# A decoder layer on one core: one stage for q, k, v, the cross-attention matrices and the first maxima

## The chip, the cores and the metric

The kernel runs on one core of a Trainium2 chip. The metric is the device time of one execution in microseconds. The kernel before takes 1764.04 us (median of 3 runs, 1760.83 to 1765.93).

## What is computed

Four sequences of 1024 tokens with 256 channels pass through one decoder layer with a layer norm after each part: self-attention with rotary positions (16 heads of 16), cross-attention over 77 context rows (16 heads of 64), and a feed-forward part with quantised weights and activations and a depthwise convolution.

```python
qkv = x @ qkv_w.T + qkv_b                      # then 16 heads of 16
q, k = apply_rotary(q, cos, sin), apply_rotary(k, cos, sin)
out = softmax(q k^T * D**-0.5) v               # then out @ proj_w.T + proj_b
x = layernorm(x + out)
q = x @ Wq; k = context @ Wk; v = context @ Wv # 16 heads of 64
x = layernorm(x + softmax(q k^T / 8) v @ Wo + bo)
h = bit_linear(x, w1); h = silu(depthwise_conv1d(h)); x = layernorm(x + bit_linear(h, w2))
```

Where `bit_linear` rounds weights to -1, 0, 1 by the mean of their magnitudes, and activations to 8 bits by the row's maximum.

## The kernel before

`build` calls four stages in turn; each is a block in which the five engines run their own lists and meet at the end.

`cross_matrices` makes, once per batch, the products Wq k^T (`cross_qk`, 256 x 1232) and v Wo (`cross_vo`, 1232 x 256), so that the token layers need no q or v of their own. k and v come from 32 matmuls per weight pair (L754); heads are laid out with zeros between them in `k_spread` and `v_spread`, multiplied on the full array (L772, L783) and copied out by ScalarE (L803, L805) and VectorE (L852). VectorE also sums and rounds the two FFN weights (L822 to L839).

`attention_inputs` makes q, k and v in 16 tiles (4 batches of 4 tiles m). For each tile TensorE projects 128 channels of q or k for 1024 tokens (L196) and V of 256 tokens (L205). ScalarE adds the bias (L241) and issues two DMAs that swap neighbouring rows (L245, L246). GpSimd multiplies by the cosines (L279), VectorE by the sines (L289) and adds (L295). The rotated value is split into three bf16 parts: ScalarE rounds (L252, L256), VectorE takes the rests (L302, L312). VectorE adds v's bias (L307). SyncE stores V (L161) and the parts (L166), and loads xT of batches 2 and 3 (L180) behind each of the first two batches. After batch 1 it loads the q and k of group 0 with 24 DMAs (`load_qk`, L77 and L79). In the last batch VectorE takes 32 of the 64 first maxima after tile 2 and 32 after tile 3 (L320), from scores of 512 columns (L218).

`self_attention` runs over 16 groups (batch, 4 heads). While a group's scores are exponentiated, the maxima of the next are taken in 32 pairs (L501, L577), so that the next group's q and k must be in memory. At its start SyncE loads groups 1 and 2; the slots q[0..3], k[0..3] rotate. `token_layers` does projection, cross-attention and feed-forward; it reads `cross_qk` and `cross_vo` (L978, L983) and uses vo in L1068.

Every list is written out by hand, in order; semaphores are waited for in that order, so an instruction that waits holds all behind it on its engine.

## Time and profile before

| | |
|---|---|
| median of the runs | 1764.04 us |
| the profiled execution | 1772.46 us |
| its span, first to last instruction | 1770.5 us |
| granted TensorE clock, mean of the span | 0.892 |
| TensorE busy | 1430.0 us (81%) |
| VectorE busy | 1306.5 us (74%) |
| ScalarE busy | 911.8 us (51%) |
| GpSimd busy | 433.7 us (24%) |

The profile is of one execution. Names: PE is TensorE's matmuls and PEld its weight loads, DVE is VectorE, ACT ScalarE, POOL GpSimd, SP SyncE; a q behind a name (SPq, ACTq) marks issues of DMAs. L12 is line 12 of the kernel. An f32 matmul shows as two instructions. In a timeline a row is the start, the duration and, in brackets, the idle time ahead of it and what ended it. The granted clock (PEclk) is a share of 2.4 GHz, so 0.5 is 1.2 GHz.

### The profile page before, as it was taken

The page shows a single profiled execution, that of the slowest core. Times are in us where ns is not written, and L with a number is a line of the kernel's source. Part 1 is how long each engine was busy: PE and PEld are TensorE (multiplying, and loading weights), DVE is VectorE, ACT ScalarE, POOL GpSimd, SP SyncE. Part 2 cuts the span into 40 slices and gives each one's busy share as a digit, 9 for nine tenths or more (in the row PEclk, how much of TensorE's full clock was granted, in tenths as well). Part 3 has the DMA queues.
Part 4 walks back from the last instruction along what each step waited for, and adds up shares of the span by engine and source line. Part 5 has one row for each costly group of instructions (what it writes and reads, how often), then busy time and mean ns, then how long its engine had stood idle before and what let it go on. Part 6 is the DMA issues. An engine that isn't in the chain of part 4 may idle for free. (4 is left out here: it accounts for less than half of the span.)

```text
span 1770.5 us, 23598 instructions
## 1 busy us (share of the span) xinstructions
PE 1430.0 (81%) x6826; PEld 637.2 (36%) x6826; DVE 1306.5 (74%) x1775; ACT 911.8 (51%) x1472; POOL 433.7 (24%) x360
## 2 busy tenths in 40 slices
PE   5977575899989998999999977887767876877523
PEld 4844220122212221222222224665545555545402
DVE  3346587688878886888888725769877986887666
ACT  1223211577767775777777751237613751573170
POOL 2032211000000000000000003426473547446355
PEclk9988765899999998999999998999888988988756
DMA  7446732322222221122220122040004001100000
GB/s 228 203 160 232 222 135 63 100 58 55 56 57 53 56 55 49 39 57 55 56 80 13 45 88 73 0 130 1 1 29 126 0 0 38 44 1 0 16 8 24
DMA packets 98330, 119.80 MB, mean 68 GB/s; under 512 B 17120, under 2 KB 75424, under 8 KB 96160
## 3 DMA queue, kind: packets, MB, share of 16 engines
q1 hardware_dynamic: 95648, 109.95, 20.7%
q10 hardware_dynamic: 2560, 8.39, 1.2%
q8 instruction: 57, 0.93, 0.2%
q14 instruction: 65, 0.53, 0.1%
HBM read 69.46 MB, written 40.17 MB: 62 GB/s over the span
## 5 line engine op out<-in xcount | busy, mean ns | idle before, releaser
L577 DVE TENSOR_REDUCE halves<-self_for_max 128x2 f32<-128x1024 f32 x480 | 565.8, 1220 | 111.4 <-PE self_for_max L501 110.7
L635 ACT ACTIVATE self_probs<-self_scores 128x512 f32<-128x512 f32 x1024 | 530.7, 605 | 213.9 <-PE self_scores L513 209.8
L527 PE MATMUL self_acc<-self_probs,self_v 128*32 128x512 f32 x2048 | 281.8, 615 | 2.4 <-issue 1.4
L513 PE MATMUL self_scores<-self_q,self_k 112*128 112x512 bf16 x768 | 238.4, 386 | 8.7 <-ACT self_probs L635 4.0
L1068 PE MATMUL tok_y_ps<-tok_vo,tok_pT 128*128 128x256 f32 x640 | 163.4, 416 | 32.0 <-DVE tok_rp L1342 30.1
L501 PE MATMUL self_for_max<-self_k,self_q 48*128 48x512 bf16 x768 | 151.9, 392 | 15.3 <-DMA self_k<-parts 11.7
L563 POOL TENSOR_TENSOR x<-x,proj_b 128x2048 f32<-128x2048 f32 x1 | 4.5, 4523 | 630.4 <-DMA x<-in_x 630.4
L1068 PEld LDWEIGHTS tok_y_ps<-tok_vo,tok_pT 128*128 128x128 f32 x640 | 133.7, 212 | 64.7 <-DVE tok_rp L1342 27.3
L1025 PE MATMUL tok_s_ps<-tok_qk,tok_rT 128*128 128x462 f32 (+1 forms) x384 | 142.6, 522 | 5.4 <-DVE tok_e L1366 3.3
L501 PEld LDWEIGHTS self_for_max<-self_k,self_q 48*128 48x128 bf16 x768 | 37.0, 93 | 264.7 <-issue 239.6
L1054 PE MATMUL tok_t_ps<-ident,tok_e 128*128 128x128 f32 x320 | 56.4, 318 | 85.6 <-POOL tok_e L1270 57.4
L1184 ACT COPY tok_pT<-tok_t_ps 128x512 f32<-128x512 f32 (+1 forms) x96 | 46.4, 514 | 149.9 <-PE tok_t_ps L1054 148.7
L513 PEld LDWEIGHTS self_scores<-self_q,self_k 112*128 112x128 bf16 x768 | 58.8, 97 | 137.9 <-ACT self_probs L635 76.8
L1276 POOL TENSOR_TENSOR tok_cv<-tok_side,tok_cv 128x1024 f32<-128x1024 f32 x32 | 79.6, 2488 | 93.0 <-ACT tok_side L1195 92.7
L513 PE MATMUL self_scores<-q,k 112*128 112x512 bf16 x256 | 84.2, 407 | 17.7 <-ACT self_probs L635 9.0
L1025 PEld LDWEIGHTS tok_s_ps<-tok_qk,tok_rT 128*128 128x128 f32 x384 | 74.0, 195 | 67.0 <-issue 59.4
L1270 POOL TENSOR_TENSOR tok_e<-tok_e,tok_csum 128x1232 f32<-128x1232 f32 x32 | 78.4, 2451 | 64.3 <-DVE tok_csum L1376 64.3
L1304 POOL TENSOR_TENSOR tok_g<-tok_g,tok_rows 128x2048 f32<-128x2048 f32 x16 | 74.3, 4668 | 16.6 <-ACT tok_rows L1210 16.6
L1054 PEld LDWEIGHTS tok_t_ps<-ident,tok_e 128*128 128x128 f32 x320 | 40.4, 159 | 104.4 <-issue 42.2
L1191 ACT ACTIVATE tok_cv<-tok_hs,conv_b,tok_taps_dq 128x1024 f32<-128x1024 f32 x32 | 39.5, 1235 | 53.7 <-DVE tok_hs L1410 53.4
L279 POOL TENSOR_TENSOR qkv_by_cos<-qkv_plain,x 128x1024 f32<-128x1024 f32 x16 | 42.3, 2643 | 97.8 <-ACT qkv_plain L241 97.8
L527 PEld LDWEIGHTS self_acc<-self_probs,self_v 128*32 128x32 f32 x2048 | 41.0, 109 | 67.8 <-issue 60.5
(149 smaller groups left out, 1919.4 us busy)
## 6 DMA issues: line engine op xcount, KB each, us to landing
parts<-qkv_part SPq DMA_DIRECT2D x48, 256.0 KB, 2.5
self_q<-parts SPq DMA_DIRECT2D x144, 64.0 KB, 2.7
self_k<-parts SPq DMA_DIRECT2D x144, 64.0 KB, 2.4
qkv_swapped<-qkv_plain ACTq DMA_DIRECT2D x32, 256.0 KB, 2.4
values<-qkv_v_ext SPq DMA_DIRECT2D x32, 256.0 KB, 2.7
self_v<-values SPq DMA_DIRECT2D x16, 512.0 KB, 4.6
cross_vo<-cm_vo_out SPq DMA_DIRECT2D x4, 1280.0 KB, 4.5
tok_vo<-cross_vo SPq DMA_DIRECT2D x4, 1280.0 KB, 8.5
```

The costliest lines, as they stand in the source:

```text
L501: mm = nc.tensor.matmul(for_max[:, n % 2, odd], q[gl][rows, half, h, tile * P:(tile + 1) * P], k[gl][rows, h, keys * HALF:(keys + 1) * HAL ...
L513: nc.tensor.matmul(scores[:, (UNITS * gl + w) % 3], k[gl][0:KT_ROWS, h, tile * P:(tile + 1) * P], q[gl][0:KT_ROWS, half, h], start=True, s ...
L527: mm = nc.tensor.matmul(acc[VW * h:VW * (h + 1)], v[gl % 2][:, tile, h], probs[:, step % 2, h], start=(tile == 0), stop=(tile == 7), tile_ ...
L577: nc.vector.tensor_reduce(halves[:, half, first:first + 5:4, keys], for_max[:, n % 2], AX.X, ALU.max).then_inc(max_taken, 1)
L635: nc.scalar.activation(probs[:, step % 2, h], scores[:, (UNITS * gl + w) % 3], ACT.Exp, scale=float(D) ** -0.5).then_inc(exp_done, 1)
L1025: mm = nc.tensor.matmul(s_ps[:, j, 0:n], rT[:, c, k * P:(k + 1) * P], qk[:, c, BH * S * j:BH * S * j + n], start=(c == 0), stop=(c == CC - 1))
L1054: mm = nc.tensor.transpose(t_ps[:, chunk % 2, j % 4 * P:(j % 4 + 1) * P], e[:, k % 2, j * P:(j + 1) * P], ident[:])
L1068: mm = nc.tensor.matmul(y_ps[:], pT[:, k % 2, j], vo[:, j], start=(j == 0), stop=(j == JT - 1))
L1184: nc.scalar.copy(pT[:, k % 2, 4 * chunk:4 * chunk + n].rearrange("p j n -> p (j n)"), t_ps[:, chunk % 2, 0:n * P]).then_inc(s["pT_taken"], 1)
L1270: nc.gpsimd.tensor_tensor(heads, heads, csum[:, k % 2].unsqueeze(2).to_broadcast([P, H, S]), ALU.mult).then_inc(s["pn_done"], 1)
L1276: nc.gpsimd.tensor_tensor(cv[:, m % 2], side[:], cv[:, m % 2], ALU.add).then_inc(s["c2_done"], 1)
L1304: nc.gpsimd.tensor_tensor(g[part], g[part], rows[:, part[2]].unsqueeze(1).to_broadcast([P, FT // 2, HALF]), ALU.mult).then_inc(s["u_done"], 1)
```

## The change

`cross_matrices` only names its outputs; its work moves into `attention_inputs`, which is written out without loops. In the 16 tiles the rotation is all VectorE's (cosines, sines in place, sum) and is done one tile ahead; `rot` and `rest` have two buffers; ScalarE adds biases three tiles ahead and copies V out of PSUM without its bias; GpSimd has no product. v's bias goes through the output projection once and is added to `proj_b`. The input loads are reordered: first what tile 0 needs. After the tiles come 32 steps: VectorE reduces pairs of maxima (2 x 512 columns), and beside each TensorE makes a part of the cross matrices: steps 0 to 7 keys and values of a chunk, steps 8 to 15 two query products each, steps 16 to 31 two value products each, every product as two matmuls on 64 rows, one per head, all copied out by ScalarE. Keys and values lie in the memory of the parts, the outputs in `plain` and `swapped`. `cross_vo` becomes `cross_rows`, [4, 1232, 256], loaded with two DMAs, and the last chunk of L1068 takes 80 rows. Group 1's q and k are loaded into the memory of `num` and `inv` before self-attention; `projT` and `proj_b` are loaded in this stage; the loads of batch 0's heads get a wait on `scores_done`. The weights are summed before the maxima and rounded after them.

```diff
+def slot_views(u):
+
+    q = u["num"][:].rearrange("p c l -> p (c l)").bitcast(BF16).rearrange("p (a h l) -> p a h l", a=2, h=HG)
+    k = u["inv"][:].rearrange("p c l -> p (c l)").bitcast(BF16).rearrange("p (h l) -> p h l", h=HG)
+    return q, k
...
+        of_parts = part[:].rearrange("p w m l -> p (w m l)").bitcast(F32)
+        kvT = of_parts[:, 0:2 * HC * NB * S].rearrange("p (w c n) -> p w c n", w=2, c=HC)
+        of_plain = plain[:].rearrange("p m l -> p (m l)")
+        QUAD = 4 * S
+        qk_out = of_plain[:, 0:2 * NB * QUAD].rearrange("p (s b n) -> p s b n", s=2, b=NB)
+        vo_out = swapped[:].rearrange("p m l -> p (m l)").rearrange("p (s h n) -> p s h n", s=2, h=HC)
...
+            load(w[:], by_chunk(t["qkv_wT"]), w_in)
+            load(xT[0][:], by_chunk(t["xT"][0]), x_in[0])
+            load(qk_bias[:], t["qk_b"], w_in)
+            load(cos, t["cos"], tables_in)
+            load(sin, t["sin"], tables_in)
+            load(xT[1][:], by_chunk(t["xT"][1]), x_in[1])
+            load(ctxT[:], by_chunk(t["ctxT"], CK), small_in)
+            load(wk[:], by_chunk(t["wk"], CK), small_in)
+            load(wv[:], by_chunk(t["wv"], CK), small_in)
+            load(w_raw[:, 0].rearrange("p (c n) -> p c n", c=CC), by_chunk(t["w1T"]), ffn_in)
+            load(w_raw[:, 1].rearrange("p (c n) -> p c n", c=FT), by_chunk(t["w2T"]), ffn_in)
+            load(wqT[:], by_chunk(t["wqT"]), products_in)
+            load(wo[:], by_chunk(t["wo"]), products_in)
...
+                sp.wait_ge(v_ext_done, n + 1)
+                for e in range(2):
+                    sp.dma_start(t["values"][b, :, 2 * m + e].rearrange("g p x -> p g x"),
+                                 v_ext[:, n % 2, e].rearrange("p (g h) x -> p g (h x)", g=NG)).then_inc(v_out[n % 2], 16)
+
+                sp.wait_ge(tile_done, n + 1)
+                for which in range(3):
+                    sp.dma_start(t["parts"][m // 2, b, which, m % 2 * P:(m % 2 + 1) * P, :],
+                                 part[:, which, m]).then_inc(parts_out[m], 16)
+                if m == 3 and b + 2 < NB:
+
+                    sp.wait_ge(v_done, n + 1)
+                    load(xT[b][:], by_chunk(t["xT"][b + 2]), x_in[b])
+                if n == 6:
...
+            sp.wait_ge(gaps_done, 4)
+            load_qk(sp, t, q1, k1, 0, 1, next_in)
+
+            for st in range(2 * HG):
+                half, quad = st // 4, st % 4
+
+                sp.wait_ge(cross_taken, KV + 2 * (st + 1))
+                sp.dma_start(t["cross_qk"][:, :, half, quad * QUAD:(quad + 1) * QUAD].rearrange("b p n -> p b n"),
+                             qk_out[:, st % 2]).then_inc(qk_stored[st % 2], 16)
+            for st in range(2 * NB):
+                b, first = st // 2, st % 2 * HC
+
+                sp.wait_ge(cross_taken, KV + QK + 4 * (st + 1))
+                sp.dma_start(t["cross_rows"][b, first * S:(first + HC) * S].rearrange("(h s) n -> s h n", s=S),
+                             vo_out[0:S, st % 2]).then_inc(vo_stored[st % 2], 16)
...
+                if n >= 2:
+                    pe.wait_ge(plain_done, n - 1)
...
+                if n >= 2:
+                    pe.wait_ge(v_ext_done, n - 1)
...
+            def query_products(n):
+
+                half, c = n // HC, n % HC
+                free_bank(KV + n)
+                bank = cross_bank(KV + n)
+                for odd in range(2):
+                    rows = slice(DX * odd, DX * (odd + 1))
+                    mm = nc.tensor.matmul(bank[:, odd, 0:NB * S], wqT[rows, c, half * P:(half + 1) * P], kvT[rows, 0, c],
+                                          start=True, stop=True)
+                mm.then_inc(cross_done, 1)
...
+                    mm = nc.tensor.matmul(bank[0:S, odd, 0:C], kvT[rows, 1, c, b * S:(b + 1) * S], wo[rows, c],
+                                          start=True, stop=True)
...
+                tile(n)
+            pe.wait_ge(small_in, 48)
+            for n in range(32):
+                if n < KV:
+                    keys_and_values(n)
+                max_pair(n)
+                if n == KV:
+                    pe.wait_ge(products_in, 32)
+                    pe.wait_ge(cross_taken, KV)
+                if KV <= n < 2 * KV:
+                    for e in range(2):
+                        query_products(2 * (n - KV) + e)
+                if n >= 2 * KV:
+                    for e in range(2):
+                        value_products(2 * (n - 2 * KV) + e)
+
+            pe.wait_ge(max_taken, 31)
+            pe.wait_ge(abs_done, 2)
+            nc.tensor.matmul(for_max[:, 0, 0, 0:2], ones[:], abs_sum[:], start=True, stop=True).then_inc(total_done, 1)
+            pe.wait_ge(projection_in, 80)
+            for c in range(CC):
+                mm = nc.tensor.matmul(for_max[:, 0, 1, 0:C], v_column[:, c:c + 1].to_broadcast([P, P]), u["projT"][:, c],
+                                      start=(c == 0), stop=(c == CC - 1))
+            mm.then_inc(bias_done, 1)
...
+                if n >= 4:
+                    act.wait_ge(rot_done, n - 3)
...
+            def take_values(n):
+                act.wait_ge(v_done, n + 1)
+                if n == 0:
+                    act.wait_ge(ones_done, 1)
+                if n >= 2:
+                    act.wait_ge(v_out[n % 2], 32 * (n // 2))
+                nc.scalar.copy(v_ext[:, n % 2, :, :, 0:D],
+                               v_ps[:, n % 2].rearrange("p e (h d) -> p e h d", d=D)).then_inc(v_ext_done, 1)
+
+            def take_keys_and_values(c):
+
+                if c == 0:
+                    for one in parts_out:
+                        act.wait_ge(one, 48 * NB)
...
+            for n in range(3):
+                add_bias(n)
+            for n in range(TILES):
+                first_part(n)
+                take_values(n)
+                second_part(n)
+                if n + 3 < TILES:
+                    add_bias(n + 3)
+            for c in range(KV):
+                take_keys_and_values(c)
+            act.wait_ge(rot_done, TILES)
+            for n in range(QK):
+                take_query_products(n)
+            for n in range(VO):
+                take_value_products(n)
...
+            def rotate(n):
+                m = n % 4
+                if n == 0:
+                    dve.wait_ge(tables_in, 32)
+                if n >= 2:
+                    dve.wait_ge(rest_done, n - 1)
+                dve.wait_ge(plain_done, n + 1)
+                nc.vector.tensor_tensor(rot[:, n % 2], plain[:, m], cos, ALU.mult).then_inc(cos_done, 1)
+
+                dve.wait_ge(swap_in[m], 32 * (n // 4 + 1))
+                nc.vector.tensor_tensor(swapped[:, m], swapped[:, m], sin, ALU.mult).then_inc(sin_done, 1)
+                dve.wait_ge(cos_done, n + 1)
                 dve.wait_ge(sin_done, n + 1)
-                dve.wait_ge(cos_done, n + 1)
-                nc.vector.tensor_tensor(rot[:, m], by_cos[:, m], by_sin[:, m], ALU.add).then_inc(rot_done, 1)
-
-            def body(b, m):
-                n = 4 * b + m
-                begun(b, m, 1, by_sines)
+                nc.vector.tensor_tensor(rot[:, n % 2], rot[:, n % 2], swapped[:, m], ALU.add).then_inc(rot_done, 1)
...
+            rotate(0)
+            for n in range(TILES):
+                if n + 1 < TILES:
+                    rotate(n + 1)
+                first_rest(n)
+                if n >= 1:
+                    third_part(n - 1)
+            third_part(TILES - 1)
+            dve.wait_ge(ffn_in, 32)
+            for n in range(2):
+                sum_weights(n)
+            for n in range(32):
+                take_max(n)
+            round_weights()
+            dve.wait_ge(bias_done, 1)
+            nc.vector.tensor_tensor(u["proj_b"][:], for_max[:, 0, 1, 0:C], u["proj_b"][:], ALU.add).then_inc(bias_added, 1)
...
+                    sp.wait_ge(scores_done, UNITS * (NG * (NB - 1) + 2) + 1)
                     load_attention(sp, t, u, 0, projection_in)
...
-                sp.dma_start(vo[:], t["cross_vo"][b]).then_inc(s["vo_in"], 16)
+                full = (JT - 1) * P
+                sp.dma_start(vo[:, 0:JT - 1], t["cross_rows"][b, 0:full].rearrange("(j p) n -> p j n", p=P)
+                             ).then_inc(s["vo_in"], 16)
+                sp.dma_start(vo[0:J - full, JT - 1], t["cross_rows"][b, full:J]).then_inc(s["vo_in"], 16)
...
-                    wait(pe, "vo_in", 16 * (b + 1))
+                    wait(pe, "vo_in", 32 * (b + 1))
...
-                    mm = nc.tensor.matmul(y_ps[:], pT[:, k % 2, j], vo[:, j], start=(j == 0), stop=(j == JT - 1))
+                    rows = slice(0, min(P, J - j * P))
+                    mm = nc.tensor.matmul(y_ps[:], pT[rows, k % 2, j], vo[rows, j], start=(j == 0), stop=(j == JT - 1))
```

## Rows read from the trace of the kernel before

**Rows 1.** Windows: stretch, length, busy PE, PEld, DVE, ACT, POOL; clock, DMA share, GB/s.

```profile
0.00:93.00 93.00, 68.36 (x330) 58.43 (x330) 33.46 (x47) 20.24 (x33) 11.24 (x7) 0.95 0.60 219
93.00:242.00 149.00, 105.87 (x256) 58.91 (x256) 90.88 (x76) 47.90 (x46) 45.52 (x18) 0.80 0.61 202
242.00:293.00 51.00, 38.01 (x64) 6.38 (x64) 46.84 (x72) 2.63 (x3) 0.06 (x1) 0.53 0.18 59
```

**Rows 2.** Timeline, last maximum and self-attention's start: start, duration (us), engine, line.

```profile
292.25 0.19 DVE L324 TENSOR_REDUCE neg_max<-halves 128x16 f32<-128x32 f32 x1
...
316.48 0.61 PE L501 MATMUL self_for_max<-self_k,self_q 48*128 48x512 bf16 x2 [11.70 <-DMA self_k<-parts]
```

**Rows 3.** Timeline, first matmuls of all.

```profile
10.94 2.42 PE L754 MATMUL cm_qk_ps<-cm_ctxT,cm_wk 96*128 96x308 f32 x4 [10.94 <-DMA cm_wv<-in_wv]
```

**Rows 4.** Timeline of TensorE in the tiles: L196 projection, L205 V.

```profile
93.17 6.11 PE L196 MATMUL qkv_qk_ps<-num,wqkv 128*128 128x512 f32 x8 [6.31 <-SPq L154]
99.11 1.89 PE L205 MATMUL qkv_v_ps<-wqkv,num 128*128 128x256 f32 x8
100.84 3.60 PE L196 MATMUL qkv_qk_ps<-num,wqkv 128*128 128x512 f32 x8
...
112.66 3.78 PE L205 MATMUL qkv_v_ps<-wqkv,num 128*128 128x256 f32 x8 [3.07 <-DVE qkv_v_ext L307]
116.24 4.75 PE L196 MATMUL qkv_qk_ps<-num,wqkv 128*128 128x512 f32 x8
...
149.02 3.78 PE L205 MATMUL qkv_v_ps<-wqkv,inv 128*128 128x256 f32 x8 [5.79 <-DVE qkv_v_ext L307]
152.60 3.64 PE L196 MATMUL qkv_qk_ps<-inv,wqkv 128*128 128x512 f32 x8
```

**Rows 5.** Timeline of ScalarE: bias, two swap issues, parts of tiles.

```profile
121.02 1.11 ACT L241 ACTIVATE qkv_plain<-qkv_qk_ps,qk_bias 128x1024 f32<-128x1024 f32 x1 [7.01 <-PE qkv_qk_ps L196]
...
123.33 1.06 ACT L256 ACTIVATE qkv_part<-qkv_rest 128x1024 bf16<-128x1024 f32 x1 [1.20 <-issue]
124.30 1.04 ACT L252 ACTIVATE qkv_part<-qkv_by_cos 128x1024 bf16<-128x1024 f32 x1
```

**Rows 6.** Tile qkv_swapped: its transfers, 256 KB each.

```profile
DMA to landing us min/median/max: 2.2/2.4/6.9
```

**Rows 7.** Groups by line, 92 to 293 us: busy, mean ns, idle before.

```profile
L295 DVE TENSOR_TENSOR qkv_by_cos<-qkv_by_cos,qkv_by_sin 128x1024 f32<-128x1024 f32 x16 | 28.0, 1753 | 0.0
...
L302 DVE TENSOR_TENSOR qkv_rest<-qkv_by_cos,qkv_part 128x1024 f32<-128x1024 f32 x16 | 19.4, 1215 | 0.0
```

**Rows 8.** Groups by line: ScalarE's copies out of PSUM, 308 and 512 columns.

```profile
L791 ACT COPY cm_kT<-cm_qk_ps 128x308 f32<-128x308 f32 x8 | 3.3, 415 | 24.4 <-PE cm_qk_ps L754 24.4
...
L1184 ACT COPY tok_pT<-tok_t_ps 128x512 f32<-128x512 f32 (+1 forms) x96 | 46.4, 514 | 149.9 <-PE tok_t_ps L1054 148.7
```

**Rows 9.** Timeline: load of group 0, xT of batch 3, TensorE after it.

```profile
178.41 0.75 SPq L77 DMA_DIRECT2D q<-parts  x1
...
194.27 0.46 SPq L180 DMA_DIRECT2D inv<-in_xT  x1
...
201.80 6.41 PE L196 MATMUL qkv_qk_ps<-inv,wqkv 128*128 128x512 f32 x8 [9.73 <-DMA inv<-in_xT]
```

**Rows 10.** Groups by line: VectorE on the FFN weights, 28 to 60 us.

```profile
L822 DVE TENSOR_REDUCE cm_abs_sum<-cm_w_raw 128x1 f32<-128x2048 f32 x2 | 4.5, 2276 | 0.0
L832 DVE TENSOR_SCALAR cm_w_raw<-cm_w_raw,cm_w_scale 128x2048 f32<-128x2048 f32 x2 | 2.5, 1284 | 0.0
```

**Rows 11.** Timeline of TensorE in steady self-attention: L501 maxima, L513 scores.

```profile
600.68 0.39 PE L501 MATMUL self_for_max<-self_k,self_q 48*128 48x512 bf16 x2
601.00 0.61 PE L513 MATMUL self_scores<-self_q,self_k 112*128 112x512 bf16 x2
```

**Rows 12.** Transfers of two tensors: first cross_qk (1232 KB), then tok_vo (1280 KB).

```profile
DMA to landing us min/median/max: 4.4/4.8/5.4
...
DMA to landing us min/median/max: 5.6/8.5/9.4
```

More of the change, by code:

```diff
@@ new lines, in max_pair, with free_bank, keys_and_values @@
+                mm.then_inc(max_scores, 1)
+            def free_bank(r):
+                if r < 2:
+                    pe.wait_ge(v_ext_done, TILES)
+                else:
+                    pe.wait_ge(cross_taken, r - 1)
+            def keys_and_values(c):
+                free_bank(c)
+                bank = cross_bank(c)
+                for of_v, weights in enumerate((wk, wv)):
+                    for cc in range(2):
+                        mm = nc.tensor.matmul(bank[:, of_v, 0:NB * S], weights[:, cc, c * P:(c + 1) * P], ctxT[:, cc],
+                                              start=(cc == 0), stop=(cc == 1))
+                mm.then_inc(cross_done, 1)
@@ L313, in body @@
-                if isinstance(b, int) and m >= 2:
-                    for n in range(32 * (m - 2), 32 * (m - 1)):
-                        take_max(n)
+                nc.vector.tensor_tensor(part[:, 2, n % 4], rest[:, n % 2], part[:, 1, n % 4],
+                                        ALU.subtract).then_inc(tile_done, 1)
             def take_max(n):
-                half, key_half = n // 32, n % 2
+                half, pair, tile, keys = n // 16, n // 8 % 2, n // 2 % 4, n % 2
                 dve.wait_ge(max_scores, n + 1)
-                nc.vector.tensor_reduce(u["halves"][:, half, n // 2 % 16, key_half:key_half + 1], for_max[:, key_half], AX.X,
+                first = 8 * pair + tile
```

486 lines of the change are left out of this document (179 added, 307 removed).

## The prediction

> **What bounds the kernel now.** I read the busy times by stage first [rows 1]. There are four stretches: the cross matrices (0 to 93 us), the q, k, v tiles (93 to 242), the last tiles with the first maxima between them (242 to 293), and then self-attention and the token layers, which the change hardly touches. In the first 293 us no engine is full except in parts. From 242 to 293 VectorE is busy 46.84 of 51 us, while TensorE stands at a granted clock of 0.53 and ScalarE does 2.63 us of work. Self-attention then starts with a hole: TensorE sat idle 11.70 us until the q and k parts of group 1 had landed [rows 2]. The time lies at the front in chains, not in a full engine: a tile takes (242 - 93) / 16 = 9.3 us although VectorE has only 90.88 / 16 = 5.7 us of work for it. So I follow the new chains link by link. The clock of the new front runs from the span's start. Before, its last instruction ends at 292.25 + 0.19 = 292.44 [rows 2].
>
> **Start.** The inputs of tile 0 now come first: qkv_wT 768 KB and xT 1024 KB, 1792 KB. Before, 231 + 768 + 768 = 1767 KB came first, and TensorE started at 10.94 [rows 3]. I take 11.2. A first projection on a cold TensorE took 6.11 us [rows 4], so it ends at 17.3. ScalarE adds the bias and issues two swaps: 121.02 to 123.33 = 2.31 us per tile [rows 5]. The swap lands with 9.9 MB of input loads on the same DMA engines: 2.4 us is the median of all swaps, 6.9 the longest [rows 6]; I take 6.9, which gives 26. Two VectorE steps after it (1.22 each, [rows 7]) make rot(0) 28.5. ScalarE in the meantime has waited for projection 2: V0 1.73, projection 1 3.43 (3.60 less the tail of 0.17 that overlaps the next), V1 1.73, projection 2 3.43 end at 27.6; bias and issues at 29.95, first part 0.97, the copy of V0 about 0.55 (a 128x512 copy took 0.514, [rows 8]). So V0 is copied out at 31.45. If the swap waited behind all loads it would land near 36 and this point moves by 8 us.
>
> **The new loop of a tile.** VectorE has five 128x1024 steps of 1.22 us: 6.1 us. The by-cosine product leaves GpSimd, and with it should go what stretched VectorE's sum of the two products to a mean of 1.75 us where the same form elsewhere took 1.22 [rows 7]; v's bias leaves VectorE for the projection. But another chain is longer. V(n+2) on TensorE waits for ScalarE's copy of V(n) (wait_ge(v_ext_done, n-1) in tile n). Behind it in TensorE's queue stands projection n+3, for which ScalarE waits in add_bias(n+3), and behind that in ScalarE's queue stand two swap issues, first_part(n+1) and the copy of V(n+1), which frees V(n+3). One turn: V 1.73 (99.11 to 100.84), projection 3.60 and a signal 0.05, bias and issues 2.31, first part 0.97 (123.33 to 124.30), copy 0.55, signal 0.05: 9.25 us [rows 4, 5, 8]. TensorE idles 3.9 us of it, in one piece.
> Such gaps have cost clock in this trace: after an idle of 3.07 us V and the projection took 3.78 + 4.75 instead of 1.89 + 3.60, after 5.79 us 3.78 + 3.64 [rows 4]. That is 3.0 and 1.9 us more, V at 1.2 GHz throughout. I take 1.9, since the cold V alone costs that and the projection was cold in one case only: 11.1 us per turn; bounds 9.25 and 12.2. The Trainium skill, TensorE: Matmul & The Clock Gate, section Loop structure matters more than you think, says that a loop with a long wait between bursts keeps TensorE cold; this trace agrees with its V of 3.78 against 1.89 us.
> VectorE (6.1) and DMA are no bound at this pace: a tile moves 7 x 256 KB = 1.84 MB, and from 93 to 242 us the engines moved 202 GB/s at a share of 0.61, 331 when full [rows 1], so 5.5 us.
> V(13) is copied at 31.45 + 13 x 11.1 = 175.8. SyncE adds a stall: after the parts of tile 6 (near 112) it issues 24 loads of group 0, which took from 178.41 to the end of the ident load behind them, 15.4 us, and only then tile 7's stores (2.8) and the load of xT for batch 3, which took 7.5 us (194.27 to 201.80) [rows 9]. That is 112.4 + 15.4 + 2.8 + 7.5 = 138. Projection 12 would run at 131.5 + 3.6 = 135, so 3 us, and 1 for the clock: 179.8. The load for batch 2 lands near 87 and is in time. From the copy of V(13) the end of tile 15 is 11 us off: rest, third part, rotation of 15 (3.6), and six VectorE steps: 190.8. So the 16 tiles themselves get no faster, 179 us from start to end of which the first 20 are loads and ramp; the 93 us ahead of them go away.
>
> **Cross matrices beside the maxima.** Copying k and v waits for the last parts stored, since they lie in the same memory: some 4.7 us for issue and landing (a swap of the same 256 KB landed in 2.4 [rows 6], three stores are issued here), 195.5. VectorE sums the weights in between (2 x 2.28, [rows 10]) and is free at 195.3.
> Steps 0 to 7: four f32 matmuls of 308 columns, each 1.73 / 4 x 308 / 256 = 0.52 [rows 4], 2.07; one maxima pair: two 48-row matmuls ran together, 0.39 for x2, and took 0.32 until the next instruction (600.68 to 601.00); 0.213 is 512 columns at 2.4 GHz, so about 0.1 is the change of array shape [rows 11], and I take as much for the change back. 2.5 us a step; two steps are done ahead: 6 x 2.5 + 2.5 for a cold start = 17.5, then the last copy: 214.5.
> Steps 8 to 15: two queries products of 2 x 308 columns, 64 rows each. No row shows f32 on half the rows. They run together as the maxima pairs do, or one after the other: 1.03 or 2.05, with the maxima 1.35 or 2.4. ScalarE's two 616-column copies are between 0.514 (512) and 2 x 0.415 (308) each, about 0.67, 1.34 [rows 8]. Stores: two buffers; a store of 616 KB lands in 2.4 us (256 KB) to 4.8 (1232 KB) [rows 6, 12]; I take 3.6: (3.6 + 0.1 + 1.34) / 2 = 2.5 a step, 20 us: 234.5.
> Steps 16 to 31: 2 x 0.43 + 0.32 = 1.2 with pairs together, 2.1 without; two copies 1.03; stores (3.6 + 0.1 + 2.06) / 4 = 1.44. I take 1.7 for the handing over, 27 us: 261.5. VectorE's 32 maxima are twice as wide as the 64 before, which filled most of its 46.84 us [rows 1]: at most 1.4 each, 45 in all, wholly under these 66 us; if that cover went they would cost 45.
> The Trainium skill, TensorEngine Tiling (Array Packing), Theoretical Speedup, gives up to 2x for 64 rows; its Key Properties say that a change of mode drains the engine, which speaks against putting the maxima between full-height matmuls. The trace prices that change at 0.1 us.
> Tail: TensorE's sum 0.7, two small steps 0.33, six passes over the weights of at most 1.28, 7.7 [rows 10], the bias product 0.5: 270.7. Before, these passes lay in the first stage on the path too.
>
> **Sum.** The front ends at 270.7 instead of 292.4: 21.7 us saved. Group 1 is already in memory: 11.7 saved [rows 2]. At self-attention's start one load of 24 DMAs is left on SyncE instead of two; the second maxima rows are stored behind it, 27 us before they are wanted, so nothing. The added wait on scores_done before the loads of batch 0's heads is met when SyncE gets there, since the sums of group 2 were stored just before it. The two loads in place of one for vo: it took 5.6 to 9.4 us [rows 12] and TensorE never waited for it, so nothing; without that cover at most its own 9.4 a batch. The last chunk with 80 rows instead of 128 streams as many columns: nothing. Total 33.4 us. The profiled execution took 1772.46 (span 1770.5), so 1739.1 by it. The median of the runs, 1764.04, is 8.4 lower; the stages lie at the front, not where the two could differ, so I take the saving off the median: 1730.6.
>
> **Rivals.**
> A. TensorE keeps 2.4 GHz in the tiles. For it: the gap of 3.9 us is near the 3.07 that cost clock. 13 x 1.9 = 25 less, but the wait for batch 3's xT grows from 4 to 9: 20 less, 1711. Against: every gap of that kind cost clock before.
> B. The stores of the cross matrices pace the second half, the slower side. Place: two buffers of qk_out and vo_out, stored in packets of 1.2 and 1 KB instead of 10 KB. At the 9.4 us that the longest cross_vo transfer took [rows 12], a store step is (9.4 + 0.1 + 1.34) / 2 = 5.4, 8 x 5.4 = 43 instead of 20, and (9.4 + 0.1 + 2.06) / 2 x 8 = 46 instead of 27: 42 more, 1773. It decides from a landing of about 7.7 us on, where the 33 us are eaten. Against: 256 KB landed in 2.4 to 2.7.
> C. TensorE stays at 1.2 GHz through the maxima, as it did from 242 to 293 (0.53, [rows 1]): 12 us in steps 0 to 7, 8 and 10 in the others, 1761. Against: here it has 1.2 us of work in 1.7 to 2.5, there 0.2 in 0.7.
> D. The change does not do what it says for self-attention: something else holds group 1's maxima (values, rows of maxima). 11.7 more: 1742. The trace names only self_k.
>
> **How the numbers follow.** Forecast 0.60, A 0.15, B 0.07, C 0.06, D 0.12. The forecast's own range is 1715 to 1746 (turn 10.3 to 12, serial pairs +8, the first swap +8). A measurement tells 0.3%, 5.3 us: from 1758.7 to 1769.3 is no change. The range goes from 1705 (A, with quicker stores) to 1755: B and C, and the low tail of A, are left out, 0.17. Faster 0.88, same 0.06, slower 0.06.
>
> **What would show it.** In the changed profile: turns of ScalarE's bias step 11 us apart with TensorE idle 3.9 us before each V, waiting for ScalarE's copy; V at 3.7 us; the last third part near 191; neg_max and the weight passes ending near 271; no wait on self_k. Wrong would be: turns at 9.2 (A), ScalarE's copies waiting for the cross stores (B), a clock near 0.5 after 200 us (C), or a TensorE gap after the first scores (D).

## The result, and the profile after

The changed kernel takes 1738.88 us (median of 4 executions, 1735.08 to 1741.38) beside 1764.99 for the kernel before (1760.83 to 1768.11): a ratio of 0.985 (0.982 to 0.987), 26.1 us less. A second set of runs on another chip, below, gave 1736.07 against 1769.15, 33.1 us less. Forecast were 33.4 less, 1730.6. The two profiled executions, 1772.46 and 1735.08, are 37.4 apart, the one near the top of its kernel's executions and the other at the bottom; part of this is scatter between executions, which the last experiments go into.

| | before | after |
|---|---|---|
| span of the profiled execution | 1770.5 | 1733.3 |
| end of the front (the last instruction ahead of self-attention) | 292.44 | 273.86 |
| first scores of self-attention | 299.23 | 280.56 |
| granted TensorE clock, mean | 0.892 | 0.899 |

The windows of the profile after, by the stages of the new front (columns as in [rows 1]):

```profile
8.00:196.00 188.00, 121.81 (x263) 68.47 (x264) 94.18 (x81) 58.97 (x64) 3.54 (x2) 0.80 0.64 209
196.00:204.00 8.00, 6.79 (x16) 3.14 (x15) 6.47 (x4) 0.96 (x2) 0.00 (x0) 0.50 0.89 292
204.00:208.00 4.00, 4.00 (x10) 2.38 (x10) 0.00 (x0) 0.28 (x1) 0.00 (x0) 0.55 0.42 110
208.00:222.00 14.00, 13.73 (x56) 7.98 (x57) 6.82 (x6) 4.03 (x6) 0.00 (x0) 1.00 0.23 62
222.00:241.00 19.00, 14.81 (x90) 7.17 (x88) 11.57 (x11) 10.64 (x17) 0.00 (x0) 0.91 0.66 233
241.00:267.00 26.00, 21.52 (x156) 8.80 (x154) 19.66 (x19) 16.86 (x32) 0.00 (x0) 1.00 0.61 196
```

The tiles take 188 us with TensorE at work for 121.81 of them, the maxima with the cross matrices some 71 us. From 208 us on these run at 2.4 GHz for nearly all of the time, where [rows 1] had 0.53. TensorE in the tiles, where L285 is V and L276 the projection:

```profile
8.05 6.16 PE L276 MATMUL qkv_qk_ps<-num,wqkv 128*128 128x512 f32 x8 [8.05 <-DMA qk_bias<-in_qk_b]
...
51.51 3.78 PE L285 MATMUL qkv_v_ps<-wqkv,inv 128*128 128x256 f32 x8 [3.93 <-ACT qkv_v_ext L400]
55.09 4.75 PE L276 MATMUL qkv_qk_ps<-inv,wqkv 128*128 128x512 f32 x8
63.77 3.37 PE L285 MATMUL qkv_v_ps<-wqkv,inv 128*128 128x256 f32 x8 [3.93 <-ACT qkv_v_ext L400]
66.93 3.96 PE L276 MATMUL qkv_qk_ps<-inv,wqkv 128*128 128x512 f32 x8
```

These are the turns of the forecast: 3.93 us idle (forecast 3.9), ended by ScalarE's copy of V, and then V at 3.4 to 3.8 us instead of 1.89 [rows 4]. ScalarE in one turn, and at the end of the tiles (ACTq are the swap issues):

```profile
47.62 1.11 ACT L377 ACTIVATE qkv_plain<-qkv_qk_ps,qk_bias 128x1024 f32<-128x1024 f32 x1 [5.10 <-PE qkv_qk_ps L276]
48.76 0.47 ACTq L381 DMA_DIRECT2D qkv_swapped<-qkv_plain  x1
49.27 0.61 ACTq L382 DMA_DIRECT2D qkv_swapped<-qkv_plain  x1
49.93 1.06 ACT L388 ACTIVATE qkv_part<-qkv_rot 128x1024 bf16<-128x1024 f32 x1 [1.20 <-issue]
50.89 0.57 ACT L400 COPY qkv_v_ext<-qkv_v_ps 128x512 f32<-128x512 f32 x1
...
182.68 0.57 ACT L400 COPY qkv_v_ext<-qkv_v_ps 128x512 f32<-128x512 f32 x1
...
203.03 0.67 ACT L409 COPY qkv_part<-qkv_v_ps 128x616 f32<-128x616 f32 x1 [8.64 <-DMA parts<-qkv_part]
...
220.98 0.67 ACT L409 COPY qkv_part<-qkv_cross_ps 128x616 f32<-128x616 f32 x1 [1.92 <-PE qkv_cross_ps L317]
```

From 47.62 to the end of the copy at 51.46 are 3.84 us, the 2.31 + 0.97 + 0.55 of the forecast. 203.03 is where the last parts have landed, 220.98 the last copy of keys and values. The waits from 222 to 267 us (sum, number, longest) and the tail of the front:

```profile
ACT qkv_plain L418 <- DMA cross_qk<-qkv_plain: 7.0, 6, 1.8
ACT qkv_swapped L427 <- DMA cross_rows<-qkv_swapped: 6.0, 6, 1.7
```

```profile
266.25 2.48 DVE L515 TENSOR_SCALAR qkv_w_raw<-qkv_w_raw,qkv_w_scale 128x2048 f32<-128x2048 f32 x2
...
273.44 0.42 DVE L542 TENSOR_TENSOR proj_b<-qkv_qk_ps,proj_b 128x256 f32<-128x256 f32 x1
```

ScalarE waits 13 us for its two buffers to be stored, small beside the 45 us of these steps: the stores set their pace but far from rival B's price. And self-attention's start, where [rows 2] had the hole of 11.70 us:

```profile
284.14 1.94 PE L743 MATMUL self_acc<-self_probs,self_v 128*32 128x512 f32 x8 [0.20 <-DMA self_v<-values]
286.00 0.41 PE L717 MATMUL self_for_max<-inv,num 48*128 48x512 bf16 x2
286.35 0.61 PE L729 MATMUL self_scores<-q,k 112*128 112x512 bf16 x2
```

### The profile page after: what moved, and what is told of

Its sections match the earlier page's. It is cut to its first block and busy times, and to the rows that moved or that the text cites. A ratio compares the mean times of both kernels' runs of the same rounds, so it can differ in the third digit from the quotient of the medians.

```text
span 1733.3 us, 23049 instructions
## 1 busy us (share of the span) xinstructions
PE 1397.1 (81%) x6745; PEld 614.7 (35%) x6758; DVE 1279.1 (74%) x1707; ACT 933.7 (54%) x1512; POOL 382.5 (22%) x343
## 5 line engine op out<-in xcount | busy, mean ns | idle before, releaser
L743 PE MATMUL self_acc<-self_probs,self_v 128*32 128x512 f32 x2048 | 277.1, 613 | 0.9 <-ACT self_probs L851 0.7
L1095 PE MATMUL tok_y_ps<-tok_vo,tok_pT 128*128 128x256 f32 (+1 forms) x640 | 168.4, 425 | 31.3 <-DVE tok_rp L1369 29.5
L729 PE MATMUL self_scores<-self_q,self_k 112*128 112x512 bf16 x512 | 158.9, 386 | 6.5 <-ACT self_probs L851 4.0
L1095 PEld LDWEIGHTS tok_y_ps<-tok_vo,tok_pT 128*128 128x128 f32 (+1 forms) x640 | 136.9, 217 | 64.6 <-DVE tok_rp L1369 25.7
L717 PE MATMUL self_for_max<-self_k,self_q 48*128 48x512 bf16 x512 | 99.9, 387 | 3.0 <-DVE halves L793 3.0
L717 PEld LDWEIGHTS self_for_max<-self_k,self_q 48*128 48x128 bf16 x512 | 24.5, 92 | 165.5 <-issue 149.4
L729 PE MATMUL self_scores<-num,inv 112*128 112x512 bf16 x256 | 80.2, 388 | 1.8 <-DMA num<-self_max_rows_t 0.6
L480 DVE TENSOR_TENSOR qkv_rest<-qkv_rot,qkv_part 128x1024 f32<-128x1024 f32 x16 | 19.6, 1224 | 76.4 <-ACT qkv_part L388 76.4
L729 PEld LDWEIGHTS self_scores<-self_q,self_k 112*128 112x128 bf16 x512 | 39.4, 97 | 96.7 <-ACT self_probs L851 57.2
L377 ACT ACTIVATE qkv_plain<-qkv_qk_ps,qk_bias 128x1024 f32<-128x1024 f32 x16 | 17.8, 1113 | 96.5 <-PE qkv_qk_ps L276 96.5
```

Source lines behind the costliest of these rows:

```text
L717: mm = nc.tensor.matmul(for_max[:, n % 2, odd], q[gl][rows, half, h, tile * P:(tile + 1) * P], k[gl][rows, h, keys * HALF:(keys + 1) * HAL ...
L729: nc.tensor.matmul(scores[:, (UNITS * gl + w) % 3], k[gl][0:KT_ROWS, h, tile * P:(tile + 1) * P], q[gl][0:KT_ROWS, half, h], start=True, s ...
L743: mm = nc.tensor.matmul(acc[VW * h:VW * (h + 1)], v[gl % 2][:, tile, h], probs[:, step % 2, h], start=(tile == 0), stop=(tile == 7), tile_ ...
L1095: mm = nc.tensor.matmul(y_ps[:], pT[rows, k % 2, j], vo[rows, j], start=(j == 0), stop=(j == JT - 1))
```

## The experiments

Each kernel's saving below is against the runs of the kernel before beside it, so kernels of different sets are compared by these savings. The median of before was 1769.15 us (8 executions) in the set of the first four, 1768.62 (7) in that of the next four, then 1768.73 (11) and 1768.28 (9). A saving by medians is sure to some 4 us.

**The changed kernel again.** No edit.

> The changed kernel once more, for a second pair of profiles. The medians gave 26 us less than before, the two profiled executions 37 us. In the profiles the front gives 18.7 us and the stretch of self-attention 18.0, of which the end of the hole gives 11.7 to 14.6 and 3.4 us are unexplained. If the mechanism gives 33 us and the rest is scatter of single executions, this pair shows a front ending at 273 to 275 us and first scores near 280.6, the same to 0.5 us, and a difference of the medians between 26 and 37. If something else in self-attention or the token layers gained or lost, its stretch differs here from the first profile by the same amount in the same place.

1736.07 us (1733.24 to 1738.96), ratio 0.982 (0.980 to 0.984): 33.1 less. The forecast's 33.4 lies in this interval of savings (28 to 36) and just above that of the first runs (22 to 32). Front and first scores repeat within 1.1 us (272.75 and 279.47, beside 273.86 and 280.56), not within the 0.5 expected; the stretch of self-attention repeats.

**The turn taken apart: TensorE's order.** Projection n+1 goes ahead of V(n), so ScalarE's queue has its input early and V finds its bank free.

```diff
-            for n in range(TILES):
-                tile(n)
+            project(0)
+            for n in range(TILES):
+                if n + 1 < TILES:
+                    project(n + 1)
+                value_tile(n)
```

> TensorE projects q or k of tile n+1 before it makes V of tile n; nothing else changes. Theory (the turn of 11 us is the chain copy of V(n), V(n+2), projection n+3, bias n+3, two swap issues, first part, copy of V(n+1)): projection n+3 no longer stands behind V(n+2), the chain is cut, a turn falls to what VectorE needs, 5.9 to 6.5 us, and TensorE, busy 5.2 of it, stays at 2.4 GHz. The waits for xT grow since tiles come faster, by 5 and 10 us. The front ends 40 to 50 us earlier; total near 1690 us (1680 to 1700). Rival (turns are paced by VectorE's steps or by the stores): the turn stays above 10 us and the total within 8 us of the changed kernel's.

1694.26 us (1690.65 to 1698.51), ratio 0.959: 41.8 less than the changed kernel beside it. TensorE's timeline:

```profile
72.41 1.89 PE L289 MATMUL qkv_v_ps<-wqkv,inv 128*128 128x256 f32 x8
74.13 3.60 PE L276 MATMUL qkv_qk_ps<-num,wqkv 128*128 128x512 f32 x8
...
111.98 5.74 PE L276 MATMUL qkv_qk_ps<-inv,wqkv 128*128 128x512 f32 x8 [21.49 <-DMA inv<-in_xT]
```

A turn of 5.2 us for TensorE alone, 5.7 to 6.0 measured between bias steps: the turn of 11.5 was the loop through ScalarE's queue, with the clock that its gap cost. What had been hidden now stands open: xT of batch 3 is waited for 21.49 us, where in the changed kernel the turn with that wait was only 5.2 us longer than the others.

**The clock's share of the turn.** Four matmuls more of 512 f32 columns, results unused, between projection and V of tiles 2 to 14, in the gap.

```diff
+                if 2 <= n < 15:
+                    for e in range(4):
+                        nc.tensor.matmul(cross_ps[:, e % 2], w[:, 0, 0:P], x[:, 0, 0:HALF], start=True, stop=True)
```

> Four extra f32 matmuls of 512 columns (3.43 us at 2.4 GHz) between projection n and V n of tiles 2 to 14, into PSUM banks that are free in this stage; their results are not used. Theory (the gap of 3.9 us costs clock): TensorE has no long gap, V and projection take 1.73 + 3.6 again, a turn takes 9.3 to 9.6 instead of 11.5, and of 13 x 2 = 26 us some 3 to 6 come back in the wait for batch 3's xT: 20 us less than the changed kernel, about 1719. Rival (the clock is not what stretches the turn): extra work on TensorE gains nothing or costs up to 13 x 1 us.

1717.55 us (1710.13 to 1720.84), ratio 0.972: 18.5 less, by doing more.

```profile
61.62 3.60 PE L282 MATMUL qkv_cross_ps<-inv,wqkv 128*128 128x512 f32 x8
65.77 1.99 PE L288 MATMUL qkv_v_ps<-wqkv,inv 128*128 128x256 f32 x8 [0.56 <-ACT qkv_v_ext L403]
67.60 3.60 PE L276 MATMUL qkv_qk_ps<-inv,wqkv 128*128 128x512 f32 x8
```

V starts come 9.4 us apart (56.36, 65.77, 75.26), the 9.25 of the forecast's chain; the remainder to 11.5 is the cold V and projection. In the profiles the front ends 18.7 us earlier (255.14 against 273.86). Rival A was right on its price (19.6 less than the forecast, 18.5 here) and wrong that this kernel would have it.

**Group 1 loaded late.** As before the change, at self-attention's start.

```diff
-            load_qk(sp, t, q1, k1, 0, 1, next_in)
...
             load_v(0, 0, True)
+            load_group(0, 1)
```

> The q and k of group 1 are loaded at the start of self-attention again, as before the change; all else is the changed kernel. Theory (the hole at the start of self-attention is that load's, and it also leaves TensorE cold afterwards): TensorE waits near 12 us for the maxima of group 1 and the total rises by 11.7 to 14.6 us. Rival (the hole would be filled by another wait, or the load in the maxima's stage costs as much as it saves): within 4 us.

1751.43 us (1749.79 to 1761.16), ratio 0.992: 15.4 more.

```profile
298.84 0.61 PE L715 MATMUL self_for_max<-inv,num 48*128 48x512 bf16 x2 [10.48 <-DMA inv<-parts]
299.38 1.04 PE L727 MATMUL self_scores<-q,k 112*128 112x512 bf16 x2
```

The hole is back, 10.48 us, and behind it a score pair takes 1.04 us instead of 0.61. From first to last values matmul of self-attention it is 740.5 us instead of 725.8 in the changed kernel beside it: 14.7. So the hole cost some 11 us of idleness and 3 to 4 of slow clock, and the forecast had counted only the first.

**Rounding beside the maxima.** The six passes over the weights, 8 us at the end of the front, go between maxima 1 to 6.

```diff
+                if n == 2:
+                    pe.wait_ge(max_taken, 1)
+                    pe.wait_ge(abs_done, 2)
...
+                    pe.wait_ge(quant, 1)
...
             for n in range(32):
                 take_max(n)
-            round_weights()
+                if 1 <= n <= 6:
+                    round_step(n - 1)
```

> The sum over partitions is made before the third pair of maxima and each of the six rounding passes follows one of the maxima 1 to 6, where VectorE stood idle 1.37 us a step; the tail keeps only v's bias. Theory (the tail of 8.1 us from 265.3 to 273.4 is on the path, and under the keys and values it is covered): the front ends 7 to 8 us earlier, less up to 1 us for the third pair, which waits for the scale: 6 to 8 us less than the changed kernel. Rival (steps 0 to 7 are paced by VectorE as soon as the passes join): 0 to 3 us.

1733.08 us (1729.82 to 1741.46), ratio 0.979 (0.977 to 0.981): 2.4 less than the changed kernel by medians, which is within their error; a miss. The profiled execution, 1741.46, is the slowest of five, the others lie at 1729.82 to 1733.49. The timeline of the stage's end:

```profile
276.65 0.58 ACT L431 COPY qkv_swapped<-qkv_cross_ps 77x512 f32<-77x512 f32 x1
277.70 0.42 DVE L550 TENSOR_TENSOR proj_b<-qkv_qk_ps,proj_b 128x256 f32<-128x256 f32 x1 [1.99 <-PE qkv_qk_ps L369]
...
282.10 1.70 DVE L813 CAST self_parts_max<-neg_max 128x16 bf16<-128x16 f32 x1 [3.97 <-PEq L103]
```

VectorE is done at 278.12 and starts self-attention only at 282.10. The last value products are copied at 277.23 and SyncE then waits 3.7 us for their store to land, and the stage with it; the passes had covered that time. In the changed kernel 0.6 us lay between VectorE's end and its start in self-attention. From the last copy to that start it is 4.9 us instead of 8.4, so of 8 us 3.5 could come, before the scatter below.

**Three store buffers instead of two.**

```diff
-        qk_out = of_plain[:, 0:2 * NB * QUAD].rearrange("p (s b n) -> p s b n", s=2, b=NB)
+        qk_out = of_plain[:, 0:3 * NB * QUAD].rearrange("p (s b n) -> p s b n", s=3, b=NB)
...
-                    act.wait_ge(qk_stored[st % 2], 16 * (st // 2))
+                    act.wait_ge(qk_stored[st % 3], 16 * (st // 3))
```

> Three buffers instead of two for both outputs of the cross matrices, nothing else. In the changed kernel ScalarE waits 7.0 us for stores of cross_qk and 6.0 us for stores of cross_rows. Theory A (the wait is the latency of a store, 3.3 us, against the making of the next buffer): most of it goes, 8 to 12 us less. Theory B (the DMA engines are the bound: 616 KB per 1.6 us would be 385 GB/s): the waits come back one buffer later, 0 to 4 us less.

1727.43 us (1724.37 to 1731.23), ratio 0.976: 41.2 less than before, 8 more saved than by the changed kernel. ScalarE's 13.0 us of waits for stores become 3.3, all for cross_qk:

```profile
ACT qkv_plain L421 <- DMA cross_qk<-qkv_plain: 3.3, 5, 1.1
```

The profiles agree: from the last copy of keys and values to the last of the value products it is 36.3 us instead of 44.5. Rival B's mechanism is there, then, at a fifth of its price of 42 us.

**Loads earlier.** The kernel `order` with the xT loads ahead of the parts' stores and group 0's 24 loads in six portions behind tiles 7 to 12.

```diff
+                if m == 3 and b + 2 < NB:
+                    sp.wait_ge(v_done, n + 1)
+                    load(xT[b][:], by_chunk(t["xT"][b + 2]), x_in[b])
                 sp.wait_ge(tile_done, n + 1)
...
-                if n == 6:
+                if n == 7:
...
-                    load_qk(sp, t, u["q0"], u["k0"], 0, 0, group_in)
+                if 7 <= n < 13:
+                    load_part(sp, t, u["q0"], u["k0"], group_in, n - 7)
```

> The reordered TensorE list, and on SyncE xT of the next but one batch is loaded ahead of the parts of its tile, and the 24 loads of group 0 are issued in six portions of four behind tiles 7 to 12 instead of at once behind tile 6. Theory (the 9.5 and 21.5 us that TensorE waited for xT with the new order come from the place of these issues on SyncE): 20 to 28 us less than with the order alone, near 1670 us, turns of 6 us without a break. Rival (the DMA engines are full at 6 us a tile: 1.84 MB at 331 GB/s is 5.5 us, and the loads come on top): the waits turn into longer swaps and stores, under 12 us less.

1681.77 us (1673.11 to 1685.97), ratio 0.949: 86.9 less than before, 12 more than by `order`, and 20 to 28 were expected. Its windows, the tiles and the steps of the keys and values:

```profile
30.00:140.00 110.00, 82.12 (x222) 44.96 (x220) 92.70 (x79) 53.39 (x60) 3.54 (x2) 0.87 0.94 310
145.00:172.00 27.00, 27.00 (x60) 14.44 (x60) 7.96 (x7) 4.04 (x7) 0.00 (x0) 0.50 0.11 31
```

In the first the DMA engines are at 0.94, and the tiles gained all the same what was expected: the last third part ends at 131.95 instead of 151.93 in `order`, 20.0 us earlier, so in the tiles the rival does not hold. The second shows where the gain went in this execution, the slowest of the four, and was a surprise. TensorE is busy for all of the 27 us and the granted clock stays at 0.50; steps of the maxima are 4.95 us apart (145.45, 150.39, 155.34) where the changed kernel has 2.59 (208.34, 210.94, 213.53). Five such steps are 12 us. The profile of `round_early` has the same at 208 to 222 us, and that of `buffers3` (clock 0.66 there) for part of them:

```profile
208.00:222.00 14.00, 13.75 (x29) 7.62 (x30) 8.65 (x9) 1.83 (x3) 0.00 (x0) 0.50 0.21 58
```

**All four together** (`order_loads`, three buffers, early rounding).

> All four together: TensorE's order, SyncE's order, three output buffers, rounding under the maxima. If they are independent their savings add: 42 + 24 + 7 + 8 us off the changed kernel, near 1655 us. If the buffers or the loads are held by the DMA engines, 1665 to 1675.

1669.49 us (1660.42 to 1675.92), ratio 0.945: 99.1 less than before. The parts' own savings add up to about that: 86.9 + 8.1 + 2.4 = 97.4. The 1655 that was expected is missed. 1669.49 lies in the range of the expectation's alternative, but its reason (buffers or loads held by the DMA engines) is not shown. Its four executions lay near 1662 and near 1675, which the last runs go into.

**The scatter.** First the same kernel again:

> The kernel fast again, unchanged, as the base of the next run and for the scatter of its executions: 1660.4, 1664.1, 1674.9 and 1675.9 us in the run of it, which look like two clusters 12 us apart. Theory: in some executions TensorE stays at 1.2 GHz in steps 2 to 7 (a step took 4.95 us there in the profile of order_loads, from 145 to 172 us, and 2.59 at 2.4 GHz; 5 steps are 11.8 us). Then the executions lie again near 1662 and near 1675, median 1665 to 1675. Rival: the scatter comes from all over the kernel; then they fill the range evenly.

1662.36 us, below the 1665 to 1675 expected: 1658.86, 1659.46, 1660.65, 1664.07, 1665.23 and 1677.13. One execution of six lies apart, two of four before. Then matmuls whose results are unused keep TensorE at work from the last values tile to the landing of the parts, `fill(14)` ahead of step 0 and `fill(12)` behind it:

```diff
+            def fill(count):
+                for e in range(count):
+                    nc.tensor.matmul(cross_ps[:, e % 2], w[:, 0, 0:P], w[:, 1, 0:HALF], start=True, stop=True)
+
+            fill(14)
             pe.wait_ge(small_in, 48)
             for n in range(32):
+                if n == 1:
+                    fill(12)
```

> fast with TensorE kept at work before the maxima: 14 matmuls of 512 f32 columns behind the last values tile and 12 behind step 0, whose results are not used (they fall in the 8.7 us that it waits for ScalarE and in the time until the parts have landed). Theory (cold stretches make the slow executions): step 0, 1 and 2 run at 2.4 GHz, 2.59 us apart, the slow executions go, and all lie within 6 us near 1656 to 1662; against fast_again 6 to 12 us less in the median. Rival (the scatter has another cause): the same two groups, shifted by the 2.4 us that a warm step 2 saves at most, or by nothing. If the fill delays step 2 instead, up to 3 us slower.

1660.96 us (1659.10 to 1663.03, 5 executions). The median moved by 1.4 us, where 6 to 12 were expected, but no execution lies apart. A fill matmul was sized at half its time and the fill held step 1 back: the front ends at 204.56 instead of 200.41 in the profile of the run before. That this cost nothing in the total has another cause, below. The same with 6 and 12 in the changed kernel:

> The changed kernel with 6 such matmuls ahead of step 0 and 12 behind it. Its executions so far were 1733.2 to 1741.4, less spread than those of fast. Theory: step 2, cold so far (TensorE at 0.50 until about 207 us), runs at 2.4 GHz, which saves up to 2.4 us, and the upper half of the executions goes: 2 to 6 us less than the 33.1 saved by the changed kernel, near 1731 to 1735 beside a kernel before of 1769. Rival: no difference.

1734.03 us (1732.51 to 1734.61): 34.7 less than before. Its five executions lie within 2.1 us, where the eight of the changed kernel lay within 8.1 (1733.24 to 1741.38). From 196 us on its windows have the clock at 1.00, as against 0.50 and 0.55 above. But the expected reason is not what kept the total: the fill holds step 1 back here too, and the front ends at 276.88, 3.0 us later than in the changed kernel. Last, 7 and 5 in the fast kernel:

> fast_fill with 7 and 5 extra matmuls instead of 14 and 12. One of 512 f32 columns took 0.88 us there (two instructions of 0.44: 24 in 10.57 us), twice what the fill was sized with, so the fill of 12 held step 1 back until 148.72 where the parts had landed near 141; the maxima of step 2 were reduced at 151.32, and at 145.40 and 145.92 in the two profiles of fast. With 5, step 1 begins near 139 and step 2 near 142, at 2.4 GHz: 6 us less than fast_fill, near 1655, executions within 5 us of each other. Rival: the shorter fill leaves TensorE idle before the parts land and it falls to 1.2 GHz again; then the scatter is back and the median stays near 1662.

1655.48 us (1652.27 to 1657.42), ratio 0.937 (0.935 to 0.939): 112.8 less than before, as expected. Its windows over the time in which the repeated fast kernel had 0.50 and 0.76:

```profile
131.00:146.00 15.00, 13.74 (x50) 7.51 (x48) 10.79 (x10) 2.24 (x4) 0.00 (x0) 1.00 0.71 224
146.00:162.00 16.00, 15.64 (x76) 8.66 (x76) 15.03 (x14) 6.71 (x11) 0.00 (x0) 1.00 0.30 92
```

So steps 0 to 7 are one place where executions part, in both kernels: without a fill they begin at 1.2 GHz behind the gaps of the last tiles, and how long TensorE then stays there, though it is busy nearly throughout, differs from one profiled execution to the next. What decides it is open. The idle ahead of step 2 isn't enough: it is 1.00 us in the last kernel, which keeps its clock, and 0.65 in `order_loads`, which stays cold.

They are not the only place. Self-attention has the same instructions in all these kernels. From its first cast of the maxima to its last values matmul it takes 735.0 to 738.1 us in the eight profiles of kernels without extra matmuls that load group 1 early, and 728.0 to 732.4 in the four with them (730.1 in the one that fills the turn). Nearly all of the difference lies in the three stretches, from cast to cast of the maxima, in which the batch changes: 153.9 to 156.5 us together without extra matmuls and 147.5 to 150.3 with them. Windows over self-attention, of `fast` and then of `fast_fill`:

```profile
200.30:938.40 738.10, 706.53 (x4032) 164.82 (x4032) 598.14 (x610) 545.57 (x1055) 7.98 (x3) 0.98 0.21 54
```

```profile
208.80:936.80 728.00, 700.93 (x4032) 164.42 (x4032) 597.81 (x610) 545.07 (x1055) 7.92 (x3) 0.99 0.21 54
```

Part of what the extra matmuls gave thus came some hundreds of us behind them. No expectation had this, no run takes it apart, and its cause is open. The fill removed the cold steps and shortened self-attention at once, and one execution of each run was profiled: that the cold steps alone made the scatter, or that their going alone narrowed it, is not shown.

## Why the prediction was right, step by step

Each mechanism of the forecast's sum was found in the profiles; several sizes were off, and that the total fits as closely as it does is luck: they cancelled. Times in the front, in us:

| step | forecast | measured | late by |
|---|---|---|---|
| first projection begins | 11.2 | 8.05 | -3.2 |
| V(0) copied | 31.45 | 29.06 | -2.4 |
| V(13) copied | 179.8 | 183.25 | +3.5 |
| end of tile 15 | 190.8 | 195.73 | +4.9 |
| parts landed | 195.5 | 203.03 | +7.5 |
| keys and values copied | 214.5 | 221.65 | +7.2 |
| query products copied | 234.5 | 240.3 | +5.8 |
| value products copied | 261.5 | 266.1 | +4.6 |
| end of the front | 270.7 | 273.86 | +3.2 |

- **Start.** Mis-sized: 1792 KB were costed like the 1767 KB of before [rows 3], but TensorE began at 8.05. The weights' DMA took 4.4 us to land. The first swap was read at 24.94, forecast at 26 (by its own terms, 17.3 + 2.31 + 6.9, it would be 26.5; V(0) does not hang on it).
- **Turn.** 11.1 forecast. Copies of V(0) to V(9) start 28.49 to 131.64: 9 turns of 11.46. Its terms held (idle 3.93, bias to copy 3.84); the clock cost 2.2 and not 1.9, since the projection behind the cold V was at times cold too (4.75), which the forecast had set aside as one case of two. Over 12 turns 0.36 is 4.3 us; the turn with the wait for xT of batch 3 took 16.66 instead of 15.1. With the early start this makes +3.5. From there to the end of tile 15 it was 12.5 us instead of 11.
- **Landing of the parts.** The term that was most off: 4.7 forecast, 7.3 measured. I took a lone transfer's landing. SyncE's issues at that point:

```profile
194.47 1.56 SPq L228 DMA_DIRECT2D parts<-qkv_part  x3
196.08 1.45 SPq L223 DMA_DIRECT2D values<-qkv_v_ext  x2
197.57 2.40 SPq L228 DMA_DIRECT2D parts<-qkv_part  x3
```

  Tile 15 follows tile 14 so closely (there is no projection left to wait for) that their stores, eight of 256 KB, go out in one row. The last is issued at 199.97, 4.2 us behind the tile's end, and lands 3.1 us later, with the DMA engines at 0.89. The loads of group 1 behind them have little part in it: without them, in `group1_late`, it was 203.82 - 196.93 = 6.9.
- **Steps 0 to 7.** 19 forecast, 18.6 measured, steady steps of 2.59 against 2.5. The profiled execution was a lucky one here; the cold steps of other profiles cost up to 12 us more. Rival C named this danger for all 32 steps; it exists in these eight, in some executions.
- **Steps 8 to 31.** 47 forecast, 44.5 measured. The products on 64 rows ran in pairs, as taken: two of 308 columns in 0.60 us (221.75 to 222.35) beside 1.14 for two on 96 rows (208.23 to 209.37). The Trainium skill, TensorEngine Tiling (Array Packing), Theoretical Speedup, gives up to 2x for dimensions of at most 64; the trace has 1.9. A store of 616 KB landed in 3.3 us as the median, 3.6 forecast. Where rival B says that it eats the 33 us from a landing of 7.7 us on, its own terms give 8.2. The tail behind the last copy took 7.7 us, 9.2 forecast.

```profile
208.23 1.30 PE L317 MATMUL qkv_cross_ps<-qkv_ctxT,qkv_wk 96*128 96x308 f32 x4
209.37 1.20 PE L317 MATMUL qkv_cross_ps<-qkv_ctxT,qkv_wv 96*128 96x308 f32 x4
...
221.75 0.79 PE L328 MATMUL qkv_v_ps<-qkv_part,qkv_wqT 64*128 64x308 f32 x4 [0.27 <-issue]
222.35 0.71 PE L328 MATMUL qkv_cross_ps<-qkv_part,qkv_wqT 64*128 64x308 f32 x4
```

- **The front** saved 18.6 instead of 21.7.
- **Self-attention's start.** 11.7 forecast, 14.7 by `group1_late` and 14.8 by the two profiles: the first scores lie 18.7 us earlier than before, the cast of the maxima at 308.11 lies 33.5 earlier than that at 341.58. The 3 us more are the slow clock behind the hole, a term that the forecast left out, though it had priced the same thing in the turn.
- **What was costed at nothing** was nothing within the traces: no wait of TensorE for vo, for batch 0's heads or for the second maxima rows, and the token layers as long as before (718.4 and 717.9 us).
- **Not forecast** were 3.3 us more within self-attention of the profiled executions. They arise where batches change: the difference of 33.3 us holds until 651.40 (684.70 before) and is 36.0 at 680.87 (716.89 before). Both kernels wait there some 3.5 us for ScalarE and go on at the low clock, and the kernel before for longer. Windows of before, and then of after, behind that wait:

```profile
686.00:696.00 10.00, 8.57 (x25) 1.14 (x25) 2.45 (x2) 3.36 (x7) 0.00 (x0) 0.50 0.30 79
696.00:706.00 10.00, 10.00 (x54) 2.03 (x50) 7.17 (x6) 6.32 (x12) 0.00 (x0) 0.86 0.35 89
```

```profile
652.00:662.00 10.00, 7.28 (x28) 1.16 (x29) 2.54 (x4) 3.69 (x7) 0.00 (x0) 0.66 0.24 66
662.00:672.00 10.00, 10.00 (x62) 2.40 (x60) 8.91 (x8) 7.78 (x16) 0.00 (x0) 1.00 0.39 102
```

Whether these 3.3 us belong to the change or to the execution of before is open. The stretch with this batch change took 55.2 us before and 52.5 after, and 52.1 to 54.1 in the seven further profiles of changed kernels that load group 1 early and have no extra matmuls; but there is one profile of before, and its 1772.46 us lie above all but one of that kernel's other executions.

Front 18.6, start 14.8 and these 3.3 make 36.7 of the 37.2 us between the spans, and the token layers the other 0.5. Front and start are 33.4, the forecast's sum by two errors of 3 us that cancel. The savings by medians, 26.1 and 33.1, differ by 7.0 us; 4.2 of them lie between the two medians of before (1764.99 and 1769.15) and 2.8 between those of the changed kernel.

The largest thing was missed in no term of the sum but beside it. The forecast had the loop that sets the turn link by link and didn't ask what it would be with two instructions exchanged: 42 us lay in the order of TensorE's list, more than the whole change brought.

## What to carry to other kernels

Where engines wait for each other in a ring, write the ring out link by link and then try each engine's order in it: the sum of the links was the turn here (9.25 without the clock, 9.4 measured), and exchanging two of them halved it. Price an idle gap of TensorE as the gap and the slow work behind it; filling the gap of a turn with matmuls that nobody needs was worth 18 us. Ahead of the maxima such matmuls also narrowed the spread of the executions, and self-attention, far behind them, got shorter; so judge a fill by the whole kernel, not by the stage it stands in. When work at a stage's end is moved away, look at what it had covered: here the landing of the last store took about half of the gain.

## What the hardware did that was not expected

- TensorE stayed at 1.2 GHz while fully busy, for 27 us in one profile (busy 27.00 of 27.00, clock 0.50), and left that level after some 15 us in the changed kernel (192.61 to 208) and some 9 in `fast` (131.14 to 140), with the same kind of instructions. The Trainium skill, TensorE: Matmul & The Clock Gate, What's actually happening, says that activity releases the throttle. TensorE did leave the low clock in each of these profiles, but the measured 27 us show that being busy was not by itself enough for it. What decides was not tried.
- With matmuls of full height and 512 columns ahead of them, the same steps ran at 2.4 GHz in the three profiles that had the fill, and executions lay within 2.1 to 5.2 us of each other instead of 5.7 to 18.3 in the same two kernels without it.
- A loop of the tiles with 0.94 of the DMA engines' time taken (310 GB/s) still ran, but swaps of 256 KB landed in 2.3 to 8.9 us, with 4.4 as median, instead of 2.4 in the changed kernel (0.64 of the DMA engines' time).
- Unused matmuls ahead of self-attention went with a self-attention that is 3 to 10 us shorter, at the same instructions (728.0 to 732.4 against 735.0 to 738.1 us). No run says why.
